# A transformer kernel on one core: the modulation vectors made inside the projection instead of in a stage before it

## The edit

`phase_modulation` is taken out. Its loads, its chain and its products go into `phase_project`. On SP the first x block is issued before 0.5 MB of layer 0's weights (`wmod_first`), the identity and the projection's weights; the other 2.5 MB of modulation weights follow the second x block and the first tables. PE makes layer 0's first two vectors (8 products of one column) before its pipeline. All others are made once, by two functions called `other_modulation`: PE's stands behind the last block's value product and ahead of the last norm, DVE's stands ahead of the last `take_norm`, and now also contains the gates' chain that block 0 had. Layer 1's four vectors are made as rows alone, and eight small transposes at PE's very end turn them into columns. The diff, with the deleted function cut (it is shown above):

```diff
--- before.py
+++ after.py
-def phase_modulation(nc, m):
...
@@ -360,6 +270,10 @@
         widest = a.take(1)
         bones_f = a.take(3 * NH)
         bones = a.take(4 * NH, dt=BF16)
+        wmod = a.take(2, KC, 6 * D)
+        c_cols, falling, silu = a.take(2, KC), a.take(2, KC), a.take(2, KC)
+        silu_wide = a.take(2, KC, P)
+        ones = a.take(P)
 
         ps_t = pb("ps_t", [P, KC, BT])
         ps_p = pb("ps_p", [P, 4, BT])
@@ -373,6 +287,9 @@
         p1s, sqs, rests, p2s, p3s = sem("p1"), sem("sq"), sem("rest"), sem("p2"), sem("p3")
         vs, vevac, nrm, nused = sem("v"), sem("v_evacuated"), sem("norm"), sem("norm_used")
         consts, tail, gate_chain = sem("consts"), sem("tail"), sem("gate_chain")
+        c_in, ident_in, wmod_first, wmod_in = sem("c_in"), sem("ident_in"), sem("wmod_first"), sem("wmod_in")
+        c_exped, silued, cols_made, cols_kept = sem("c_exped"), sem("silued"), sem("cols_made"), sem("cols_kept")
+        rows_made, rows_kept, turned_rows = sem("rows_made"), sem("rows_kept"), sem("turned_rows")
         stored = m.stored
         x_dram = m.ins["L0_attn_x"].rearrange("a (b t p) d -> p (a b) t d", p=P, t=TT)
         tab_dram = m.ins["rope"].rearrange("c p (b n) -> p b c n", n=BT)
@@ -383,6 +300,26 @@
             for w in range(4):
                 sp.sem_inc(stored[w], 16)
             sp.dma_start(bones_f, m.ins["head_ones"]).then_inc(w_in, 16)
+            for la, name in enumerate(("L0", "L1")):
+                with nc.allow_non_contiguous_dma(reason="256 words of c onto partitions"):
+                    sp.dma_start(c_cols[:, la, :], m.ins[name + "_c"].rearrange("a (k p) -> p (a k)", p=P)).then_inc(c_in, 16)
+
+            def wmod_part(la, lo, hi):
+                name = ("L0", "L1")[la] + "_wmod"
+                return wmod[:, la, :, lo:hi], m.ins[name].rearrange("(k p) n -> p k n", p=P)[:, :, lo:hi]
+
+            def load_weights_first(b, s, h):
+                if not (isinstance(b, int) and b == 0):
+                    return
+                sp.dma_start(*wmod_part(0, 0, 2 * D)).then_inc(wmod_first, 16)
+                sp.dma_start(m.ident[:], m.ins["ident"]).then_inc(ident_in, 16)
+                sp.dma_start(m.w_qkv, m.ins["qkvT"].rearrange("(k p) n -> p k n", p=P)).then_inc(m.qkv_in, 16)
+
+            def load_other_modulation(b, s, h):
+                if not (isinstance(b, int) and b == 0):
+                    return
+                sp.dma_start(*wmod_part(0, 2 * D, 6 * D)).then_inc(wmod_in, 16)
+                sp.dma_start(*wmod_part(1, 0, 6 * D)).then_inc(wmod_in, 16)
 
             def load_x(b, s, h):
                 hold(m, sp, xns, b + 1)
@@ -406,12 +343,12 @@
                     hold(m, sp, stored[w], 16 * (b + 2))
                 load_first_k(m, sp, b, m.kload_first)
 
-            pipeline(sp, [(0, load_x), (1, load_tables), (3, store(0)), (3, store(1)), (3, store(2)), (3, store(3)), (4, load_k)])
+            pipeline(sp, [(0, load_x), (0, load_weights_first), (1, load_tables), (1, load_other_modulation), (3, store(0)), (3, store(1)), (3, store(2)), (3, store(3)), (4, load_k)])
 
         @block.vector
         def _(dve):
             dve.sem_inc(rolls, 4)
-            dve.sem_inc(nused, 1)
+            dve.memset(ones, 1.0)
             dve.wait_ge(w_in, 16)
             dve.tensor_copy(bones[:, 0:3 * NH], bones_f).then_inc(consts, 1)
 
@@ -425,19 +362,42 @@
                     last = dve.bn_aggr(mv[:, s, t], stats[:, s, t])
                 last.then_inc(mvs, 1)
 
-            def finish_modulation(b, s, h):
+            steps = [0]
+
+            def link(ins):
+                steps[0] += 1
+                ins.then_inc(gate_chain, 1)
+                dve.wait_ge(gate_chain, steps[0])
+
+            def first_modulation(b, s, h):
 
                 if not (isinstance(b, int) and b == 0):
                     return
-                steps = [0]
-
-                def link(ins):
-                    steps[0] += 1
-                    ins.then_inc(gate_chain, 1)
-                    dve.wait_ge(gate_chain, steps[0])
-
-                for q in (1, 3):
-                    dve.tensor_scalar(m.mod_rows[:, q, :], m.mod_rows[:, q, :], 1.0, None, ALU.add)
+                dve.wait_ge(c_exped, 1)
+                link(dve.tensor_scalar(falling, falling, 1.0, None, ALU.add))
+                link(dve.reciprocal(falling, falling))
+                link(dve.tensor_tensor(silu, c_cols, falling, ALU.mult))
+                dve.sem_inc(silued, 1)
+                for la in range(2):
+                    for k in range(KC):
+                        last = dve.tensor_scalar(silu_wide[:, la, k, :], ones, silu[:, la, k:k + 1], None, ALU.mult)
+                last.then_inc(silued, 1)
+                dve.wait_ge(cols_made, 1)
+                dve.tensor_copy(m.mod_cols[:, 0, 0], ps_n[:, 0:KC]).then_inc(cols_kept, 1)
+                dve.tensor_scalar(m.mod_cols[:, 0, 1], ps_n[:, KC:2 * KC], 1.0, None, ALU.add).then_inc(nused, 1)
+
+            def other_modulation(b, s, h):
+
+                if not (isinstance(b, int) and b == NB - 1):
+                    return
+                dve.wait_ge(rows_made, 2)
+                for q in range(4):
+                    last = dve.tensor_scalar(m.mod_rows[:, q], ps_p[:, q // 2, q % 2 * D:q % 2 * D + D], float(q % 2), None, ALU.add)
+                last.then_inc(rows_kept, 1)
+                link(dve.tensor_copy(m.gates[:], ps_t[:].rearrange("p l (g n) -> p l g n", g=2)))
+                dve.wait_ge(cols_made, 2)
+                dve.tensor_copy(m.mod_cols[:, 0, 2], ps_p[:, 2, 0:KC])
+                dve.tensor_scalar(m.mod_cols[:, 0, 3], ps_p[:, 2, KC:2 * KC], 1.0, None, ALU.add)
 
                 dve.tensor_scalar(size, m.gates[:], -1.0, None, ALU.mult)
                 link(dve.tensor_scalar(sign, m.gates[:], 0.0, 2.0, ALU.is_ge, ALU.mult))
@@ -477,7 +437,7 @@
                                   AX.X, ALU.max).then_inc(nused, 1)
 
             pipeline(dve, [(2, roll(0)), (2, rotate(0)), (0, statistics), (2, roll(1)), (2, rotate(1)),
-                           (3, take_norm), (1, finish_modulation)])
+                           (0, first_modulation), (3, other_modulation), (3, take_norm)])
             dve.wait_ge(nused, NB + 1)
             dve.tensor_tensor_scan(k_so_far[0:2 * NH], norms[0:2 * NH], norms[0:2 * NH], 0.0, ALU.max, ALU.max).then_inc(tail, 1)
 
@@ -492,6 +452,8 @@
             dve.tensor_scalar(widest[0:1], m.reach[0:1], (SCORE_LIMIT * DH ** 0.5) ** 2 / 1.02, None, ALU.is_le).then_inc(tail, 1)
             dve.wait_ge(tail, 7)
             dve.tensor_copy(m.bounded[0:1], widest[0:1])
+            dve.wait_ge(turned_rows, 1)
+            dve.tensor_copy(m.mod_cols[:, 1], ps_p[:, 3, 0:4 * KC].rearrange("p (q k) -> p q k", q=4))
 
         @block.gpsimd
         def _(pool):
@@ -531,6 +493,8 @@
             act.sem_inc(hts, 1)
             act.sem_inc(vevac, 1)
             act.sem_inc(sqs, 4)
+            act.wait_ge(c_in, 32)
+            act.activation(falling, c_cols, ACT.Exp, scale=-1.0).then_inc(c_exped, 1)
 
             def normalise(b, s, h):
                 act.wait_ge(rst, 2 * b + 2)
@@ -542,6 +506,9 @@
             def modulate(b, s, h):
                 act.wait_ge(tr, b + 3)
                 act.wait_ge(vs, 2 * b + 2)
+                if isinstance(b, int) and b == 0:
+                    act.wait_ge(cols_kept, 1)
+                    act.wait_ge(nused, 1)
                 for k in range(KC):
                     last = act.activation(hT[:, s, k], ps_t[:, k], ACT.Identity, bias=m.mod_cols[:, 0, 0, k:k + 1],
                                           scale=m.mod_cols[:, 0, 1, k:k + 1])
@@ -577,6 +544,46 @@
             pe.sem_inc(tr, 2)
             pe.sem_inc(vs, 4)
             pe.sem_inc(nrm, 1)
+
+
+            def modulation_cols(la, q, out):
+                at = (0, 1, 3, 4)[q]
+                for mm in range(KC):
+                    for k in range(KC):
+                        last = pe.matmul(out[:, mm:mm + 1], wmod[:, la, k, at * D + mm * P:at * D + mm * P + P],
+                                         silu[:, la, k:k + 1], start=k == 0, stop=k == KC - 1)
+                return last
+
+            def modulation_row(la, at, out):
+                for k in range(KC):
+                    last = pe.matmul(out, silu_wide[:, la, k, :], wmod[:, la, k, at * D:at * D + D], start=k == 0, stop=k == KC - 1)
+                return last
+
+            def other_modulation(b, s, h):
+
+                if not (isinstance(b, int) and b == NB - 1):
+                    return
+                pe.wait_ge(wmod_in, 32)
+                pe.wait_ge(silued, 2)
+                pe.wait_ge(hts, NB + 1)
+                for la in range(2):
+                    for g, at in enumerate((2, 5)):
+                        last = modulation_row(la, at, ps_t[:, la, g * D:g * D + D])
+                last.then_inc(rows_made, 1)
+                pe.wait_ge(rolls, 2 * NB + 4)
```

(25 more changed lines are left out.)

## What the kernel has to compute

```python
mod = (_silu(L0_c) @ L0_wmod).reshape(L0_c.shape[0], 6, 1, -1)   # c: (1, 256), wmod: (256, 1536)
sa, ca, ga, sb, cb, gb = (mod[:, 0], mod[:, 1], mod[:, 2], mod[:, 3], mod[:, 4], mod[:, 5])
ga = (2 * (ga >= 0) - 1) * jnp.maximum(jnp.abs(ga), 0.25)
gb = (2 * (gb >= 0) - 1) * jnp.maximum(jnp.abs(gb), 0.25)
h = _layernorm(x, axis=-1) * (1 + ca) + sa
x = x + ga * _L0_attn_ref(h, L0_attn_qkv, L0_attn_wo)
h = _layernorm(x, axis=-1) * (1 + cb) + sb
x = x + gb * _L0_ffn_ref(...)
# then the same again with L1_c, L1_wmod and the second layer's two halves
...
```

## Baseline

| | |
|---|---|
| time, median of 3 (lowest to highest) | 2305.13 us (2302.73 to 2306.09) |
| the profiled execution: its time, its span | 2301.15 us, 2299.4 us |
| mean granted PE clock | 0.958 of full |
| busy: PE, DVE, ACT, POOL | 85%, 72%, 61%, 40% of the span |
| modulation: from the start to DVE's last instruction there | about 40 us |
| projection: the first x load issued to the `bounded` flag | 41.02 to 178.46 us |
| attention's first product | 189.32 us |

### One profiled run, no edit

How to read it: one execution, slowest core, us unless ns; L and a number is a source line. 1 busy time by engine, 2 the same in 40 slices (tenths; PEclk the granted TensorE clock), 3 DMA queues, 4 the chain that set the end, 5 groups by cost and what they waited for, 6 DMA issues and landing times. The chain is left out here.

```text
span 2299.4 us, 29864 instructions
## 1 busy us (share of the span) xinstructions
PE 1952.5 (85%) x10219; PEld 833.8 (36%) x10349; DVE 1646.3 (72%) x2199; ACT 1407.9 (61%) x1894; POOL 930.3 (40%) x817
## 2 busy tenths in 40 slices
PE   4986989988999988999899995898866649999997
PEld 3541222222222222212222222565543326777775
DVE  2776999999999999999999995576645214333332
ACT  0676899998999989999899993455542001111110
POOL 1683344433334433443333342266551730324324
PEclk8997999999999999999999998999988869999999
DMA  3463211112211021216400002100000312444441
GB/s 115 148 200 95 42 31 21 31 31 38 49 22 30 22 44 29 44 22 195 112 13 12 15 3 77 37 19 19 1 0 7 135 56 72 112 103 93 108 103 23
DMA packets 124651, 133.93 MB, mean 58 GB/s; under 512 B 35145, under 2 KB 118946, under 8 KB 123808
## 3 DMA queue, kind: packets, MB, share of 16 engines
q1 hardware_dynamic: 109920, 118.09, 18.9%
q0 software_dynamic: 14592, 14.08, 3.5%
HBM read 97.08 MB, written 50.63 MB: 64 GB/s over the span
## 5 line engine op out<-in xcount | busy, mean ns | idle before, releaser
L999 DVE SCALAR_TENSOR_TENSOR arena<-ps_s,arena 128x1024 f32<-128x1024 f32 (+1 forms) x1071 | 1147.3, 1139 | 59.1 <-ACT arena L965 48.6
L965 ACT ACTIVATE arena<-ps_s 128x1024 f32<-128x1024 f32 (+1 forms) x1194 | 1042.9, 931 | 125.1 <-PE ps_s L913 108.6
L913 PE MATMUL ps_s<-arena 128*128 128x512 bf16 (+3 forms) x2175 | 579.6, 365 | 96.6 <-DVE arena L999 52.5
L929 PE MATMUL ps_o<-arena,values 128*32 128x512 f32 (+3 forms) x4608 | 566.1, 569 | 34.5 <-ACT arena L956 29.0
L1008 POOL TENSOR_SCALAR arena<-arena 128x512 f32<-128x512 f32 x123 | 236.1, 1920 | 534.8 <-ACT arena L970 534.8
L913 PEld LDWEIGHTS ps_s<-arena 128*128 128x128 bf16 x2304 | 155.2, 97 | 687.2 <-DVE arena L999 506.8
L2121 POOL DMA_INDIRECT out<-values,slot_ids x80 | 123.8, 1547 | 304.5 <-DVE values L2085 276.2
L1936 ACT ACTIVATE arena<-g_ps_g 128x320 f32<-128x320 f32 (+1 forms) x96 | 41.9, 437 | 310.6 <-PE g_ps_u L1870 308.9
L929 PEld LDWEIGHTS ps_o<-arena,values 128*32 128x32 f32 x4608 | 94.2, 108 | 262.3 <-issue 180.5
L2058 DVE TENSOR_TENSOR arena<-g_ps_u,arena 128x320 f32<-128x320 f32 (+1 forms) x96 | 47.2, 492 | 168.1 <-ACT arena L1936 168.1
L1022 POOL TENSOR_SCALAR_AFFINE_SELECT arena<-arena 128x512 f32<-128x512 f32 (+3 forms) x146 | 80.8, 578 | 207.3 <-DVE arena L999 207.3
(11 more groups left out here) (200 smaller groups left out, 1853.3 us busy)
## 6 DMA issues: line engine op xcount, KB each, us to landing
arena<-parts_dram SPq DMA_DIRECT2D x320, 64.0 KB, 2.3
parts_dram<-arena SPq DMA_DIRECT2D x32, 384.0 KB, 2.9
arena<-parts_dram SPq DMA_DIRECT2D x24, 512.0 KB, 7.1
slots_in_dram<-in_empty_slots SPq DMA_DIRECT2D x10, 1040.0 KB, 25.0
arena<-slots_in_dram SPq DMA_DIRECT2D x16, 650.0 KB
arena<-in_L_ffn_w_gate SPq DMA_DIRECT2D x16, 352.0 KB
arena<-in_L_ffn_w_up SPq DMA_DIRECT2D x16, 352.0 KB
arena<-in_L_attn_x SPq DMA_DIRECT2D x8, 512.0 KB, 3.9
```

The lines of the kernel that those rows point to most:

```text
L913: last = pe.matmul(ps_s[:, unit.bank + i, p.at:p.at + p.width], m.k_stack[:, group.g % 2 * HG + p.head, p.kt * P:p.kt * P + P], q_stack[:, ...
L929: last = pe.matmul(ps_o[32 * p.head:32 * p.head + 32, p.w0:p.w0 + p.width], m.values_flat[:, at:at + 32], probs[:, job.at % PROB_BANKS, p. ...
L965: act.activation(probs[:, unit.slot:unit.slot + n], ps_s[:, unit.bank:unit.bank + n], ACT.Exp, scale=1.0 / DH ** 0.5).then_inc(exped, 1)
L999: dve.scalar_tensor_tensor(p, ps_s[:, unit.bank:unit.bank + n], 0.0, p, ALU.not_equal, ALU.mult).then_inc(bank, 1)
```

## On the chip

New time over old: 0.9836, so faster.

The changed kernel takes 2267.78 us (median of 8 runs, 2253.0 to 2270.87); the kernel before takes 2303.97 us (median of 8, 2301.66 to 2306.09). The ratio is 0.9836, with a 95% interval of 0.9816 to 0.9856. It is faster by 36.2 us, where 30 were forecast.

A forecast was written before the change was run, and what follows sets the result against it. It took serial chains, not a busy engine, to bound the change at head and tail: -38.5 us at the head and +8.5 at the tail sum to -30, so 2275 us from 2305.1, range 2268 to 2283.

The forecast's parts named there:

- PE's work at the projection's end: Tail: behind the last value product, ended at 168.95 us, come 9.0 us of rows and 3.4 us of columns, to 181.4.
- The head's main term, -38.5 us by the x load: Head: the first x load stands behind three small issues and leaves at about 2.5 us instead of 41.02, so 38.5 go.
- The chain from x to the first projection stays: Head: the chain from the x load to the first projection keeps its length; no gain or loss was counted.
- The first modulation products (forecast 3.4 us) fit beside the norm: Head: PE's eight one-column products, 16 instructions, cost 3.4 us and fit beside the norm.
- 1 us allowed for x sharing the queues: Head: 1 us allowed because the x load shares the queues.
- up to 2 us back from the clock: Head: the first projection used to meet a clock of 0.50; with less idle time before it, up to 2 us return.
- The tail, +8.5 us: Projection's end: rows, columns, gates' chain, last norm and flag delay SP's attention loads from 183.4 to about 191.9 us.
- 9.0 us of rows: Tail: PE's row products behind the last value product take 9.0 us.
- 3.4 us of columns: Tail: PE's column products, with the rows behind the last value product, take 3.4 us and end at 181.4 us.
- The forecast's step from 181.4 to 186.9 us: Tail: before the last norm, DVE runs its gates' chain, about 5.2 us, which waits for the columns ending at 181.4.
- The later stages keep their work: Stages after the projection: their work is unchanged; no gain or loss was counted.

## Looking back

### Why the prediction was wrong

Two terms failed: the serial chain from x to the first projection product was taken to stay as it was, and it lost 1.7 us; and PE's work at the projection's end was priced at 12.4 us and took 8.6. Both made the forecast too high, 2275 us (range 2268 to 2283) against 2267.78 measured.

The main cause of the 36.2 us was forecast rightly. It is the length of the modulation stage: the projection no longer waits behind it. The first x load leaves at 2.55 us instead of 41.02 and the first projection product starts 40.2 us earlier. With the old stage put back in front of the changed projection the kernel took 2309.3 us, 41.5 us more than the changed one. The moved work costs 5.1 us at the projection's end. 40.2 - 5.1 = 35.1 us, against 36.2 measured.

- **The head's main term, -38.5 us by the x load** (forecast leaving at 2.5 us): right, it left at 2.55 us, 38.47 us earlier.
- **"The chain from x to the first projection stays":** wrong, it lost 1.7 us (11.96 to 10.22 us from the first statistics). In the kernel before, DVE's chain of elementwise operations on the gates ran beside POOL's two last operations on block 0's inverse deviation and stretched them from 1.26 to 2.99 us; the change moved that chain to the projection's end. With that chain alone moved from block 0 to block 2, and nothing else of the kernel before changed, they took 1.26 us and the first product started 10.21 us behind the statistics.
- **The first modulation products (forecast 3.4 us) fit beside the norm:** right. They took 3.58 us and end at 12.51 us, and the transposes at 13.14 us wait for ACT.
- **1 us allowed for x sharing the queues, up to 2 us back from the clock:** the first was not needed: 3.85 us from the x load's issue to the first statistics, 3.83 before. The second is not shown: the first eight projection instructions took 5.64 us, not 6.71 as before, but over six profiles they took 5.64, 6.31 and 6.58 us with the changed start alone and 6.04, 6.09 and 6.71 us with the old stage in front. No run separates this from scatter.
- **The tail, +8.5 us:** the mechanism was right, its size was not. Products of rows and columns, last norm behind them, gates' chain, flag, SP's loads: all in the order forecast. The mis-sized terms are PE's: 9.0 us of rows measured 7.1 (126.59 to 133.67 us), and 3.4 us of columns 1.84; from the end of the last value product to the end of the columns 8.6 us passed, not 12.4. Both prices came from the old stage, where PE ran at its lower pace in all of the columns (0.215 us an instruction, 0.115 at the projection's end) and in part of the first 16 row instructions (5.40 us, where the next 16 took 3.62). The rest was about 0.6 us longer than forecast, since DVE's copy of the gates ended behind the columns (136.25 against 135.34 us). The forecast's step from 181.4 to 186.9 us also holds 0.3 us more than the 5.2 it names. The tail costs 5.1 us; with the work at the projection's end left out the stretch from the last value product to the attention's first product shrank from 27.32 to 22.84 us, where the kernel before has 22.26.
- **"The later stages keep their work":** right, and they also keep their time within the scatter of single executions. From the attention's first product to the end the profile of before has 2110.1 us and that of after 2115.1. Of these 5.0 us 4.4 lie in the tokens' stage (its first product to the experts' first product). Six profiles, of both layouts of the modulation, give for that stage:

| kernel | first attention product | tokens' stage |
|---|---|---|
| before | 189.3 us | 326.4 us |
| before, gates' chain beside block 2 | 188.3 us | 331.5 us |
| after | 152.2 us | 330.8 us |
| after, end's work left out | 150.2 us | 328.3 us |
| after, PE busy first | 154.5 us | 328.8 us |
| after, old stage put back | 194.5 us | 328.6 us |

The shortest and the longest both belong to kernels with the old modulation stage, so nothing shows that the 4.4 us are the change's. That is why the attention starts 37.1 us earlier in the profile of after while its whole span is only 32.1 us shorter, and why the medians, 36.2 us apart, are what to explain. The attention starts 2.0 us earlier than head and tail account for (37.1 against 35.1): the blocks between took 108.25 us from the first projection product to the last value product, not 110.25. With the work at the end left out the same code took 110.85 us, and the other four profiles, three of them with the old stage in front, took 110.2 to 110.6 us, so this is put down to the scatter of that one execution; no run settled it.

Put right, the forecast's own sum reads -38.5 - 1.7 + 5.1 = -35.1 us, or 2268.9 us from the median of 2303.97: 1.1 us from the measured 2267.78. The forecast of 2275 had both errors on the same side, and its range ended at 2268. That this sum comes within 1.1 us is partly luck: the changed kernel's own runs lie between 2253.0 and 2270.87 us.

### What to carry to other kernels

A stage at the start that only waits for its loads and then runs one engine is worth its whole length as soon as the next stage can start without it; count from the first load that it held back. Work moved to a stage's end costs only what outlasts whatever already ended there (here 8.2 us on DVE, 3.0 of them beside SP's issues). DVE came to the last norm 5.2 us after it was ready, since the gates' chain stood ahead of it; no run tried the other order. As an estimate it could give at most 2.9 us, what DVE still had to do between the end of that chain (141.57 us) and the stage's last write (144.44). Take prices for moved work from rows in the same surroundings as the new place, and ask which engines the moved work used to disturb.

### What the runs showed of the hardware

The granted clock reads 1.00 from the first microsecond, but PE's pace does not match it there. Windows of the kernel after:

```profile
5.00:10.00 5.00, 1.07 (x5) 1.08 (x6) 3.07 (x15) 0.00 (x0) 1.12 (x3) 1.00 1.06 388
10.00:15.00 5.00, 4.36 (x20) 3.98 (x20) 1.92 (x10) 2.07 (x4) 0.80 (x3) 1.00 1.06 394
...
20.00:25.00 5.00, 5.00 (x22) 3.45 (x21) 2.59 (x5) 1.55 (x3) 0.00 (x0) 1.00 0.60 204
```

And a row of the kernel before:

```profile
53.33 1.94 PE L588 MATMUL ps_t<-ident,arena 128*128 128x128 f32 x8 [15.75 <-ACT arena L539]
```

With 1.00 in the column, 16 one-column instructions took 3.58 us at 9 us and 1.84 us at 133 us; in the kernel before, 16 row instructions took 5.40 us and the next 16, of the same shape, 3.62 us. With products of ones put ahead of them the first 16 one-column instructions took 1.95 us. Eight transposes of the same shape took 1.94 us at 13 us in the changed kernel, where the column reads 1.00, and 1.94 us at 53 us in the kernel before, where it reads 0.50; later ones take 1.04 us. So the durations say that the start runs at the lower level, 1.2 GHz, whatever the column says; the duration of a known instruction is the better witness. The Trainium skill, "TensorE: Matmul & The Clock Gate", section "What's actually happening", says that the throttled state is the default and that activity releases it; the first 16 one-column instructions agree, 3.58 us as they stand and 1.95 us behind the products of ones, while the column of the granted clock does not show it. But 64 one-column instructions in a row did not bring the faster pace in the kernel before: they took 13.78 us, 0.215 us each, and the slower pace lasted into the 256-column ones behind them.

DVE's chain of elementwise operations stretched a POOL operation on 128x4 elements from 1.05 to 2.42 us, while block 1's statistics, also DVE, left it at 1.05 us. The 2.42 us are the kernel before, the 1.05 us the same kernel with the chain alone moved away.
